# Order of transposes, sums and scatters, and a fourth staging row, in a recurrent layer gated by a mixture-of-experts layer

## The edit

Output transposes ("Y") move from behind both projections of a chunk to between them, on TensorE and on ScalarE alike. The input transposes of tiles 3 to 7 move one chunk later, and with them the router step and the sorting steps; the third sort multiplication and the reading of its ids leave the chunk loop. In the interleaved part, a block of the next slot is transposed ahead of each multiplication, and the wait for the slot's own copies stands behind the first of these transposes. A fourth staging row is added for chunk 3. Two tiles of `inter` are loaded before the second stage's end. In the last stage GpSimd's sums of unit n+2 stand ahead of the scatter of unit n and the gathers of unit n+3, where they stood behind both.

```diff
-NR = 3
+NR = 4
...
-        PE_AT[_q + 7 + _i] += [("T", _t, 2 * _i), ("T", _t, 2 * _i + 1)]
+        PE_AT[_q + (7 if _t == 2 else 8) + _i] += [("T", _t, 2 * _i), ("T", _t, 2 * _i + 1)]
...
-    PE_AT[_q + 12].append(("R", _t))
+    PE_AT[_q + 13].append(("R", _t))
...
-PE_AT[50].append(("S", 1))
-PE_AT[57].append(("S", 2))
-PE_AT[62].append(("S", 3))
-SORT_AT = {48: 1, 51: 2, 52: 3, 53: 4, 54: 5, 55: 6, 58: 7, 59: 8, 63: 9}
+PE_AT[51].append(("S", 1))
+PE_AT[58].append(("S", 2))
+SORT_AT = {49: 1, 52: 2, 53: 3, 54: 4, 55: 5, 56: 6, 59: 7, 60: 8, 61: 9}
...
-    st = [place("st%d" % r, [128, ROW], BF16, OFF_ST + 2 * ROW * r) for r in range(NR)]
+    st = [place("st%d" % r, [128, ROW], BF16, OFF_ST + 2 * ROW * r if r < 3 else OFF_LO) for r in range(NR)]
...
+        def row(c):
+            return c if c < NR else (c - 1) % 3
+
...
+                        free = g_of(SL - 1, CH - 1, 5)
+                        sy.wait_ge(w_R[free % NWB], nth(free, NWB))
+                        sy.dma_start(out=it[1][0][:, :], in_=inter[1, :, 0:16, :]).then_inc(d_it[1][0], 16)
+                        free = g_of(SL - 1, CH - 1, 7)
+                        sy.wait_ge(w_R[free % NWB], nth(free, NWB))
+                        sy.dma_start(out=it[1][1][:, 0:12 * TT], in_=inter[1, :, 16:28, :]).then_inc(d_it[1][1], 16)
...
-                    if n >= 59:
-                        gather(2 * (n - 59))
-                        gather(2 * (n - 59) + 1)
-                for b in range(10, NBK):
+                    if n >= 60:
+                        gather(2 * (n - 60))
+                        gather(2 * (n - 60) + 1)
+                for b in range(8, NBK):
                     gather(b)
...
                 for n in range(NB):
+                    if n + 2 < NB:
+                        unit(n + 2)
                     scatter(n)
                     if n + 3 < NB:
                         gather_unit(n + 3)
-                    if n + 2 < NB:
-                        unit(n + 2)
...
                     proj(q, "f", wfT)
+                    if q >= KC:
+                        do_Y(q // KC - 1, q % KC)
                     proj(q, "o", woT)
...
-                for i in range(3):
-                    last = len(PJ) - 1 - i
-                    te.wait_ge(pj_F[last % 3], nth(last, 3))
-                te.wait_ge(vl_F, len(VL))
-
...
+                do_S(3)
+                for i in range(3):
+                    last = len(PJ) - 1 - i
+                    te.wait_ge(pj_F[last % 3], nth(last, 3))
                 te.wait_ge(d_w1[0], 128)
                 for j in range(NSLOT):
-                    emptied_tr(TR["G", SB * j + SB - 1, 1])
                     for i in range(max(FC, SB)):
+                        if i < SB and j + 1 < NSLOT:
+                            do_G(j + 1, i)
+                        if i == 0:
+                            emptied_tr(TR["G", SB * j + SB - 1, 1])
                         if i < FC:
                             first(0, i, j)
-                        if i < SB and j + 1 < NSLOT:
-                            do_G(j + 1, i)
```

More of the change, by code:

```diff
@@ L100, in counts @@
                 vl[what] = len(vl)
+    vl["S", 3] = len(vl)
     for b in range(NBK):
@@ L273, in build_core @@
         NG1 = SL * CH * NSLOT
+        def row(c):
+            return c if c < NR else (c - 1) % 3
         def stored(r, rows):
-            return 16 * len(range(r, rows, NR))
+            return 16 * sum(row(c) == r for c in range(rows))
         with nc.Block() as block:
@@ L336, in _ @@
                         out=inter[:, :, c, :].rearrange("t p n -> p t n"),
-                        in_=st[c % NR][:, 0:T].rearrange("p (t n) -> p t n", t=NT),
-                    ).then_inc(d_st[c % NR], 16)
+                        in_=st[row(c)][:, 0:T].rearrange("p (t n) -> p t n", t=NT),
+                    ).then_inc(d_st[row(c)], 16)
                     if c == 20:
@@ L354, in _ @@
                     sy.dma_start(out=dst[:, :], in_=src[:].rearrange("(o d) -> o d", o=1).broadcast_to([128, D])).then_inc(d_rep, 16)
-                for t in range(1, NT):
+                sy.dma_start(out=it[1][1][:, 12 * TT:16 * TT], in_=inter[1, :, 28:32, :]).then_inc(d_it[1][1], 16)
+                for t in range(2, NT):
                     for h in range(2):
-                        if t >= 2:
-                            sy.wait_ge(u_R, 4 * (t - 1))
+                        sy.wait_ge(u_R, 4 * (t - 1))
                         sy.dma_start(out=it[t % 2][h][:, :], in_=inter[t, :, 16 * h:16 * h + 16, :]).then_inc(d_it[t % 2][h], 16)
@@ L604, in others @@
                 def others(q):
-                    t, c = q // KC, q % KC
-                    if t > 0:
-                        do_Y(t - 1, c)
                     for what in PE_AT[q]:
@@ L673, in first @@
                         te.wait_ge(vb_F[n - 4], NT * KC // 2)
+                    elif n == 3:
+                        te.wait_ge(vl_F, len(VL))
                     v = bass.RuntimeValue.of_register_unchecked(
@@ L734, in _ @@
                         for h in range(2):
-                            te.wait_ge(d_it[t % 2][h], 16 * (t // 2 + 1) + (16 if (t % 2 == 0 and h == 1) else 0))
+                            te.wait_ge(d_it[t % 2][h], 16 * (t // 2 + 1 + h))
                     te.wait_ge(v_uF, u - 3)
@@ L749, in gelu @@
                 if j == 0 and c >= NR:
-                    sc.wait_ge(d_st[c % NR], stored(c % NR, c))
+                    sc.wait_ge(d_st[row(c)], stored(row(c), c))
                 sc.drain()
                 sc.wait_ge(w_R[n % NWB], nth(n, NWB))
-                ins = sc.activation(st[c % NR][:, bass.ds(v, SW)], bank[W1BANKS[n % NWB]][:, 0:SW], AF.Gelu,
+                ins = sc.activation(st[row(c)][:, bass.ds(v, SW)], bank[W1BANKS[n % NWB]][:, 0:SW], AF.Gelu,
                                     bias=b1sel[:, j * IC + c:j * IC + c + 1])
@@ L819, in others @@
                 def others(q):
-                    if q >= KC:
-                        ev_Y(q // KC - 1, q % KC)
                     for what in PE_AT[q]:
@@ L850, in _ @@
                         gate(q, "f", f_sb)
+                        if q >= KC:
+                            ev_Y(q // KC - 1, q % KC)
                         gate(q, "o", o_sb)
@@ L869, in _ @@
                     for i in range(max(FC, SB)):
+                        if i < SB and j + 1 < NSLOT:
+                            ev_G(j + 1, i, 1)
                         if i < FC:
                             gelu(sc, 0, i, j)
-                        if i < SB and j + 1 < NSLOT:
-                            ev_G(j + 1, i, 1)
                     if j == 0:
@@ L1127, in sort9 @@
                 def sort9():
-                    v.wait_ge(vl_R, VL["S", 3] + 1)
-                    ids(idx_u[:, :], NB)
                     b3 = b1sel[:, :].rearrange("p (j c) -> p j c", j=NSLOT)
@@ L1172, in _ @@
                     do_chunk(n)
+                v.wait_ge(vl_R, VL["S", 3] + 1)
+                ids(idx_u[:, :], NB)
                 for b in range(SB, NBK):
```

## The computation

```python
xn = _layernorm(x)                       # x: 16 x 2048 x 1024
# recurrent layer, 8 heads of 128
z = rmsnorm(xn) * norm_w
f = maximum(sigmoid(z @ w_forget.T), 0.9); i = 1.0 - f
v = z @ w_input.T
o = sigmoid(z @ w_output.T)
h = f[..., None] * h + i[..., None] * v[..., None, :]   # scan over time
y = o * h.sum(axis=-1)
s = xn + y
# top-1 mixture of 4 experts, hidden size 4096
e = argmax(xn @ W_router)
g = gelu(xn @ W1[e] + b1[e]) @ Wo + bo + xn
out = x + s * silu(layer_norm(g))
```

## The kernel as it stood

| | |
|---|---|
| median of 3 runs | 1571.09 us |
| profiled execution | 1576.05 us, span 1574.2 us on its slowest core |
| spans of the eight cores | 1562.8 to 1574.2 us, granted clock 0.960 to 0.965 |
| TensorE busy | 1375.8 us (87%) |
| VectorE, ScalarE, GpSimd busy | 532.7, 652.7, 427.9 us |
| chain that ended last | PE 50%, DVE 12%, POOL 11%, issue 8%, ACT 7%, DMA 6% |
| TensorE busy in 150 to 300 us | 131.16 of 150 us |
| TensorE busy in 400 to 480 us | 59.6 of 80 us |
| TensorE busy in 520 to 540 us | 0 of 20 us |
| TensorE busy in 1160 to 1450 us | all of it; its last matmul ends near 1517 us |
| TensorE waits at L508 for copies of `ytm` | 12.8 us in 18 waits |
| TensorE waits for sorting (L582, L659) | 5.3 us each, once each |
| last four scatters issued | 1534.73, 1548.36, 1561.48, 1568.69 us |

### Its profile

The page is one execution under the profiler, slowest core; times in us unless marked ns, Lnnn a source line. Parts: engine busy times, 40 slices in busy tenths (PEclk is TensorE's granted clock), DMA queues, the critical chain, the costliest instruction groups (busy, mean ns, idle before and its releaser), DMA issues.

```text
span 1574.2 us, 28458 instructions; the slowest of 8 cores (1562.8 to 1574.2 us)
## 1 busy us (share of the span) xinstructions
PE 1375.8 (87%) x8148; PEld 740.4 (47%) x8148; DVE 532.7 (34%) x867; ACT 652.7 (41%) x1062; POOL 427.9 (27%) x386
## 2 busy tenths in 40 slices
PE   2878888897778499999999999999899999999950
PEld 1434444443455266666666666654344444444420
DVE  1466777778411000000000000000254555555555
ACT  4577788542444144444444444440122222222222
POOL 2001111134542010010101010002265656666654
PEclk9999999998899699999999999999999999999985
DMA  9734334192549693939476875839846546645332
GB/s 167 183 81 107 95 108 135 54 136 53 152 109 100 124 136 90 162 72 152 96 129 106 191 108 108 138 119 190 272 139 209 187 145 221 227 143 190 113 103 80
DMA packets 113255, 213.71 MB, mean 136 GB/s; under 512 B 6360, under 2 KB 80224, under 8 KB 111072
## 3 DMA queue, kind: packets, MB, share of 16 engines
q0 software_dynamic: 59904, 109.60, 37.1%
q1 hardware_dynamic: 53216, 102.31, 21.4%
HBM read 193.02 MB, written 67.11 MB: 165 GB/s over the span
## 4 chain that ended last, share of the span: by engine, by line
PE 50%; DVE 12%; POOL 11%; issue 8%; ACT 7%; DMA 6%; DVEq 5%; ACTq 1%; another core or an unknown queue 0%; POOLq 0%; SPq 0%
PE bank L682 37%; PE bank L591 5%; PE bank L715 4%; POOL xnb L458 4%; DMA xu<-x,idx_u 3%; DVE zv L1223 2%; POOL out L463 2%; DMA inter<-st 2%; DVE s_sb L945 2%; POOL xnu L449 2%; POOL yu L450 2%; ACT junk L772 2%; POOL xu L451 1%; DVE uts L1198 1%; DVE yv L1194 1%
## 5 line engine op out<-in xcount | busy, mean ns | idle before, releaser
L682 PE MATMUL bank<-xT,w 128*128 128x384 bf16 x3584 | 592.5, 327 | 40.2 <-ACT st L753 21.7
L682 PEld LDWEIGHTS bank<-xT,w 128*128 x3584 | 350.6, 98 | 270.4 <-issue 46.3
L753 ACT ACTIVATE st<-bank,b1sel 128x384 f32 x448 | 260.9, 582 | 363.3 <-PE bank L682 334.1
L1194 DVE TENSOR_TENSOR yv<-bank,xnb 128x512 f32<-128x512 f32 x64 | 41.2, 686 | 788.6 <-PE bank L715 622.7
L715 PE MATMUL bank<-wo_sb,itB 128*128 128x512 bf16 x1024 | 228.2, 382 | 6.6 <-DMA wo_sb<-wo 6.6
L715 PE MATMUL bank<-wo_sb,itA 128*128 128x512 bf16 x1024 | 225.9, 379 | 2.7 <-issue 2.3
L715 PEld LDWEIGHTS bank<-wo_sb,itB 128*128 128x128 bf16 x1024 | 100.6, 98 | 129.4 <-issue 10.1
L715 PEld LDWEIGHTS bank<-wo_sb,itA 128*128 128x128 bf16 x1024 | 100.1, 98 | 124.0 <-issue 4.0
L403 POOL DMA_DIRECT2D w<-w x64 | 47.7, 774 | 403.0 <-PE bank L682 380.8
L883 ACT ACT_TABLE_LOAD x32 | 41.1, 1283 | 262.2 <-DVEq L1204 262.2
L388 POOL TENSOR_SCALAR f_sb<-f_sb 128x512 f32<-128x512 f32 x64 | 45.9, 717 | 322.2 <-ACT f_sb L817 322.2
(11 more groups left out here) (166 smaller groups left out, 1114.5 us busy)
## 6 DMA issues: line engine op xcount, KB each, us to landing
w<-w POOLq DMA_DIRECT2D x64, 512.0 KB, 24.4
inter<-st SPq DMA_DIRECT2D x32, 1024.0 KB, 15.7
itA<-inter SPq DMA_DIRECT2D x8, 2048.0 KB, 11.5
itB<-inter SPq DMA_DIRECT2D x7, 2048.0 KB
x_a<-x SPq DMA_DIRECT2D x4, 2048.0 KB, 14.1
xnr<-xn SPq DMA_DIRECT2D x8, 1024.0 KB, 7.4
x_b<-x SPq DMA_DIRECT2D x4, 2048.0 KB, 13.7
ysr<-ytm SPq DMA_DIRECT2D x16, 512.0 KB, 5.8
```

The source lines that it names most:

```text
L682: ins = te.matmul(bank[W1BANKS[n % NWB]][:, 0:SW], w1k[s % 2][k][:, bass.ds(v, 128)], xT[:, (j * KC + k) * SW:(j * KC + k + 1) * SW], star ...
L753: ins = sc.activation(st[c % NR][:, bass.ds(v, SW)], bank[W1BANKS[n % NWB]][:, 0:SW], AF.Gelu, bias=b1sel[:, j * IC + c:j * IC + c + 1])
L1194: v.tensor_tensor(yv[b][:, half * TT:(half + 1) * TT], bank[2 * (n % 4) + half][:, :], xnb[b][:, half * TT:(half + 1) * TT], OP.add)
```

## Timing with the edit

Run time went up by 1.1%.

The changed kernel is slower: a median of 1593.63 us against 1572.08 us in the same comparison, with a recorded ratio of 1.011 and a 95% interval of 1.0073 to 1.0148. The prediction was 1537 us.

A forecast was written before the change was run, and what follows sets the result against it. TensorE bounds the kernel up to 1064 us, then GpSimd's 13.64 us loop matches it and alone sets the last 57 us. 1571 - 61 (front) + 27 (last stage) = 1537 us, range 1485 to 1573 us.

The forecast's parts named there:

- The loss in the last stage: Last stage: GpSimd sits out each landing with sums right behind their own gathers; net plus 27 us.
- six tile loads: Last stage: six tile loads left that overlap gathers, each costing 9 us, 54 us in all.
- shorter tail: End of the last stage: a tail 9 us shorter gives back part of the 54 us.
- shorter quiet periods: Last stage, periods without a tile load: 13.4 us against 13.64 us, slightly shorter, giving back part of the 54 us.
- The gain of the front: Stages ahead of the last one: the summed savings there, minus 61 us.
- input transposes a chunk later: Recurrent stage, waits for row tiles (15.4 us there): transposes a chunk later save some 12 us.
- output transposes between the projections: Front, 12.8 us of waits for ScalarE's copies: moving output transposes saves perhaps 5 us.
- 9 us from the sorting steps: Front: taking ids out of the path saves 9 us of two 5.3 us waits.
- the copies into `xT`: Front, TensorE's waits for xT: leading with the gathered block's transposes hides all 16.3 us.
- the staging row's 21.7 us: Front: a fourth row lets chunk 3 run during row 0's store; 14 of 21.7 us saved, chunk 4 still waiting.
- earlier tile loads: Tiles loaded before the second stage's end: some 5 us saved.
- the prediction's own way to a slower time: Every load stalls GpSimd its whole length, 14 us, and early chunks' store and weights land no sooner: 1580 us.

## Afterwards

### Why the prediction was wrong

**The main cause.** GpSimd works in program order. The change put the sums of a unit right behind the gathers of the same unit, so that GpSimd sits out each landing, and a landing that overlaps a tile load is waited for 12.6 to 15.9 us on the slowest core (10.8 to 16.1 us over the eight cores) instead of about 4 us. With that loop alone put back the changed kernel took 1542.92 us, ratio 0.977 to the kernel before; with it alone put into the kernel before, 1613.98 us over the executions that the ratio counts, ratio 1.021; the whole change has 1.011. The stretch from the first to the last scatter is 462 us in the new order, with or without the rest of the change, and 422 to 426 us in the old one.

**The loss in the last stage was foreseen, and under-sized: 27 us against 36.3 us.** The prediction said that landings would be exposed, and that six tile loads would cost 9 us each, 54 us, of which 27 us would come back: 9 us through a shorter tail, and so 18 us through shorter quiet periods. Measured on the mean of the eight cores, five loads hit a gather, and each of these periods took 22.97 us where the others took 13.98 us: 9.0 us a load, 45 us in all. (With the tile loads left out the stretch was 46.5 us shorter.) The last two periods gave back 8.8 us, as forecast. The step that failed is the give-back of the quiet periods: they took 13.98 us as before, so it was nothing instead of 18 us. The prediction itself reckoned 13.4 us for such a period against 13.64 us, which would have been 6 us over 25 periods. The sixth load, priced at 9 us, hit nothing, and that error went the other way.

**The gain of the front was over-sized, 61 us against 31.5 us.** This is the larger error, and it turned the sign. Its first part was right: 12 us from input transposes a chunk later, 5 us from output transposes between the projections and 9 us from the sorting steps make 26 us, and the first product with W1 started 26.9 us earlier. The steps that failed are the three terms behind it, which count a removed wait as time won (16.3 us for the copies into `xT`, 14 us of the staging row's 21.7 us, 5 us for earlier tile loads). Measured, 5.1 us came back in place of these 35 us up to the last stage's start, 3.4 us of them in the transposing part, and nothing from there to the first scatter (75.8 us before, 76.3 us after).

- The waits for copies into `xT` did vanish, but the part from the first product to the last transpose only fell from 95.1 to 91.7 us on the mean of the cores. At its head seven of the eight cores have a new wait of 7.0 to 8.1 us for a copy by VectorE. TensorE came to it 27 us earlier, but VectorE was done with its last chunks, the ids and the bias table only 19.0 us earlier (392.44 against 411.45 us, core 0 of both kernels). And a gap of 3.6 to 7.0 us is new in which TensorE waited for nothing that the profile shows.
- What was removed at the staging row was served before a later wait: chunk 4 needs the second slice of W1, whose last row is issued when the last transposes are made, 30.4 us earlier than before, and TensorE waited for it 8.8 to 21.8 us on the eight cores, 15.8 us on the mean. The wait for the row had been 17.3 us on the mean. With six of the slice's eight row loads replaced by a memset no core waited there, and the last stage began at 1010.8 us instead of 1029.9 us. The prediction named this load, and then took 14 us off all the same.
- The fourth staging row alone is worth nothing that can be measured: with three rows (and GpSimd's old loop) the kernel took 1549.6 us, ratio 0.980, with four 1542.92 us, ratio 0.977, the two intervals cover each other, and the last stage of TensorE starts no later with three (1028.0 us) than with four (1029.9 us in the changed kernel).
- Of the two sorting waits of 5.3 us only the later one was removed; the other is 5.8 us after. The prediction took 9 us for both. Its 26 us were reached all the same, with 10.1 us less of waits for row tiles and 6.4 us less for ScalarE's copies on the slowest cores; what made up the rest was not taken apart, so the sum is partly luck.
- The earlier tile loads gave nothing: where TensorE waited 4.3 to 6.6 us for the weights of W_o on all eight cores (5.6 us on the mean), it now waits up to 12.1 us for the second half of the first tile, 5.7 us on the mean.

**The slowest core.** The prediction had no term for a spread between the cores. A landing's length depends on what else the transfers do, and GpSimd's loop now hands it on. The first-to-last-scatter stretch is 453.7 to 468.2 us on the eight cores where it was 423.9 to 427.0 us. In the two profiled executions the slowest span rose by 11.7 us and the mean by 4.8 us, but the profiled one of the kernel before was a long one: over its twelve executions beside the experiments that the ratios count, the median of the mean span is 1565.3 us (1569.0 us in the profiled one) and that of the slowest span 1573.2 us. The three of the changed kernel have 1573.9 and 1591.6 us. So the mean rises by some 9 us and the slowest core by some 18 us: about half of the loss is spread. It also means, by an estimate from these spans, that the front typically won nearer 28 us than 31.5 us.

**The range.** It ended at 1573 us, under the 1593.63 us measured, and under the prediction's own way to a slower time, 1580 us. That way had both parts, loads that stall GpSimd for their whole length and weights that land no sooner. The chance for a time within 2% of the kernel before was 0.45, and that is where the ratio of 1.011 lies.

**How the landing reads in the trace.** The Trainium skill, page "DMA: Bandwidth & Descriptors", section "Queues, rings and completion order", says that a transfer engine goes round the queues that have work and takes a packet from each in turn. This trace fits a sharing of the engines: a gather of 512 KB from GpSimd's queue, whose landing is waited for 3.61 us when nothing else runs, is waited for 15.90 us beside two loads of 2 MB from SyncE's queue, and is used only when the transfers have run dry. How the turns were shared out no run here shows. The Trainium skill, page "Perfetto Trace Analysis", section "DMA Instruction — SWDGE (GPSIMD)", says that the profiler ends such an instruction with the making of its descriptors, not with the data. The trace agrees: the gather reads 0.94 us, and GpSimd waits for its data some 3.5 us and more behind its end.

### What to carry to other kernels

On an engine that works in order and both issues transfers and computes, put at least one period between a gather and the work that uses it; moving a sum ahead of a scatter looked like earlier work but took that period away. Price an exposed transfer by its landing beside the largest transfer that can overlap it, which was here four times the quiet one, and remember that the slowest core sets the time. Before adding up the waits that a change removes, look for the next transfer and the next engine that must be ready behind them, and for what issues that transfer: what is saved between its issue and its landing is worth only what it lets through.

### What the runs showed of the hardware

After waits of 7 to 8 us TensorE's next matmuls were slower. Timeline of TensorE in the last stage of the changed kernel, 32 matmuls a line:

```profile
1216.34 7.07 PE L725 MATMUL bank<-wo_sb,itB 128*128 128x512 bf16 x32
1231.57 9.34 PE L725 MATMUL bank<-wo_sb,itA 128*128 128x512 bf16 x32 [8.16 <-DVEq L1206]
1240.75 7.07 PE L725 MATMUL bank<-wo_sb,itB 128*128 128x512 bf16 x32
```

and its windows (the granted clock is the third number from the end):

```profile
1216.00:1224.00 8.00, 7.41 (x35) 3.15 (x33) 0.00 (x0) 0.09 (x1) 0.00 (x0) 1.00 0.97 364
1224.00:1232.00 8.00, 0.43 (x2) 0.18 (x3) 1.77 (x3) 0.00 (x0) 4.12 (x2) 0.62 0.29 121
1232.00:1236.00 4.00, 4.00 (x11) 1.42 (x10) 3.42 (x7) 1.49 (x2) 3.24 (x4) 0.50 0.45 161
1236.00:1240.00 4.00, 4.00 (x19) 1.76 (x18) 2.30 (x3) 1.50 (x2) 1.46 (x2) 0.98 0.67 206
```

Within 8.16 us of idling the granted clock fell to its lower level, 0.50 (1.2 GHz), stayed there in the first 4 us or so of the matmuls, and was back at the upper one (2.4 GHz) behind them; 32 matmuls took 9.34 us instead of 7.07 us. It came four times on this core, after waits of 7.2 to 8.3 us, with 8.77 to 9.34 us for the 32 matmuls. Here GpSimd set the pace; where TensorE sets it, such a wait would cost some 2 us more than it shows, an estimate from 9.34 - 7.07 us.

In the transposing part each of the eight cores has one gap of 3.6 to 7.0 us in which TensorE waited for nothing the profile shows (6.5 us in the rows above; 5.6 us on the slowest core of the run with six row loads replaced). No such gap of the kernel before is longer than 1.6 us there. What it is stays open; no run was made for it.
